# Sparse graph attention: four of 32 projections moved beside the first sort

**Profiler page.** The page is one execution under the profiler, slowest core; times in us unless marked ns, Lnnn a source line. Parts: engine busy times, 40 slices in busy tenths (PEclk is TensorE's granted clock), DMA queues, the critical chain, the costliest instruction groups (busy, mean ns, idle before and its releaser), DMA issues.

```text
span 681.0 us, 8271 instructions
## 1 busy us (share of the span) xinstructions
PE 514.9 (76%) x2353; PEld 392.7 (58%) x2353; DVE 480.3 (71%) x1149; ACT 319.8 (47%) x673; POOL 333.0 (49%) x342
## 2 busy tenths in 40 slices
PE   2899999353455467878598797998999577999990
PEld 1565565242333355657486576776877455777880
DVE  7454666745878898898977999799855799960121
ACT  1534244236364254656474343564554534555641
POOL 6100000047650446885377087888888888621113
PEclk9899999787777687878798798998999788999995
DMA  8999999999999566778375034546553344300001
GB/s 232 355 406 404 372 404 401 371 318 418 409 418 378 226 224 266 265 235 288 143 270 163 9 117 115 155 128 180 153 166 97 108 144 125 94 23 16 17 16 48
DMA packets 55968, 147.76 MB, mean 217 GB/s; under 512 B 14781, under 2 KB 29885, under 8 KB 47729
## 3 DMA queue, kind: packets, MB, share of 16 engines
q1 hardware_dynamic: 36016, 92.05, 36.1%
q0 software_dynamic: 19904, 55.16, 25.3%
HBM read 141.32 MB, written 20.97 MB: 238 GB/s over the span
## 4 chain that ended last, share of the span: by engine, by line
DVE 44%; PE 38%; issue 7%; POOL 4%; DMA 2%; ACT 2%; POOLq 1%; DVEq 0%; ACTq 0%
PE bank L1231 9%; PE bank L1134 7%; PE bank L1218 6%; PE bank L1116 6%; DVE ring L958 6%; DVE score L939 5%; DVE ring L938 5%; DVE ring L962 4%; POOL ring L535 3%; PE bank L1118 3%; DMA ring<-rec_scratch,rec 2%; DVE words_left L788 2%; DVE ring L763 2%; PE bank L1198 2%; DVE words L792 2%
## 5 line engine op out<-in xcount | busy, mean ns | idle before, releaser
L535 POOL DMA_INDIRECT ring<-rec_scratch,rec x172 | 221.3, 1287 | 52.4 <-issue 52.4
L590 ACT ACTIVATE adj_b_sb<-adj_i_sb 128x2048 bf16<-128x2048 int32 x64 | 121.8, 1905 | 112.6 <-DMA adj_i_sb<-in_adj 98.3
L1218 PE MATMUL bank<-h1T,w_sb 128*128 128x256 f32 x512 | 123.8, 394 | 9.6 <-ACT uT L664 9.6
L1231 PE MATMUL bank<-w_sb,uT 128*128 128x256 f32 x512 | 126.0, 402 | 3.2 <-ACT uT L664 3.1
L531 POOL DMA_INDIRECT ring<-rec_scratch,rec x32 | 42.2, 1320 | 156.8 <-issue 145.2
L1218 PEld LDWEIGHTS bank<-h1T,w_sb 128*128 128x128 f32 x512 | 99.4, 199 | 27.3 <-issue 13.8
L1231 PEld LDWEIGHTS bank<-w_sb,uT 128*128 128x128 f32 x512 | 101.4, 203 | 20.1 <-ACT uT L664 5.5
L1134 PE MATMUL bank<-adj_b_sb,bit_diag 128*128 128x256 bf16 x512 | 80.3, 322 | 14.1 <-DVE adj_b_sb L779 14.1
L664 ACT ACTIVATE uT<-bank,b_sb 128x256 f32<-128x256 f32 x128 | 58.0, 474 | 69.1 <-PE bank L1218 69.1
L1134 PEld LDWEIGHTS bank<-adj_b_sb,bit_diag 128*128 128x128 bf16 x512 | 59.1, 116 | 31.5 <-issue 13.4
L1116 PE MATMUL bank<-early,ring 128*128 128x512 f32 x128 | 63.0, 616 | 18.0 <-DMA early<-in_bv 12.4
(11 more groups left out here) (135 smaller groups left out, 703.5 us busy)
## 6 DMA issues: line engine op xcount, KB each, us to landing
adj_i_sb<-in_adj SPq DMA_DIRECT2D x64, 1024.0 KB, 8.6
rec_scratch<-y_sb SPq DMA_DIRECT2D x12, 384.0 KB, 9.2
ring<-in_xT SPq DMA_DIRECT2D x32, 128.0 KB, 7.8
rec_scratch<-uT SPq DMA_DIRECT2D x10, 384.0 KB, 9.7
rec_scratch<-ring SPq DMA_DIRECT2D x10, 384.0 KB, 9.7
ring<-rec_scratch,rec POOLq DMA_INDIRECT x204, 4.7
rec_scratch<-in_x SPq DMA_DIRECT2D x8, 384.0 KB, 9.0
rec_scratch<-in_x SPq DMA_DIRECT2D x2, 512.0 KB, 10.9
```

The costliest lines, as they stand in the source:

```text
L535: pool.indirect_dma_start(ring[:, u + 2 + i, :], None, kv_rows, bass.IndirectOffsetOnAxis(rec[:, s, i:i + 1], 0), bounds_check=2 * N - 1, ...
L590: nc.scalar.activation(adj_b_sb[:, i % BB, :], adj_i_sb[:, i % AB, :], ACT.Square, accum_out=row_sum[:, t, half:half + 1]).then_inc(adj_ca ...
L1218: ins = nc.tensor.matmul(ff1_ps_at(u, f), w1_sb[:, k, f * P:(f + 1) * P], h1T[:, k, :], start=k == 0, stop=k == KD - 1)
L1231: nc.tensor.matmul(ff2_bank(u, i)[:, 0:D], uT[:, f, i * P:(i + 1) * P], w2_sb[:, f, :], start=f == 0, stop=False)
```

**Starting point.**

| | before |
|---|---|
| time, median of 3 runs | 681.51 us (680.24 to 684.38) |
| the profiled execution | 682.82 us, span 681.0 us |
| TensorE busy | 514.9 us (76%) |
| VectorE busy | 480.3 us (71%) |
| ScalarE busy | 319.8 us (47%) |
| GpSimd busy | 333.0 us (49%) |
| the chain that ended last | DVE 44%, PE 38%, issue 7% |

**Task.**

```python
mask = adj.astype(jnp.float32) + jnp.eye(n, dtype=jnp.float32)
q = (h @ Wq.T + bq).reshape(n, N_HEADS, D_K)
k = (h @ Wk.T + bk).reshape(n, N_HEADS, D_K)
v = (h @ Wv.T + bv).reshape(n, N_HEADS, D_K)
scores = jnp.einsum('nhd,mhd->hnm', q, k) / jnp.sqrt(jnp.float32(D_K))
scores = jnp.where(mask[None, :, :] == 0, jnp.float32(-1000000000.0), scores)
attn = jax.nn.softmax(scores, axis=-1)
ctx = jnp.einsum('hnm,mhd->nhd', attn, v).reshape(n, D_MODEL)
attn_out = ctx @ Wo.T + bo
h1 = _layer_norm(h + attn_out, ln1_g, ln1_b)
ff = jax.nn.relu(h1 @ W1.T + b1) @ W2.T + b2
h2 = _layer_norm(h1 + ff, ln2_g, ln2_b)
```

**Patch.** Of the 32 projections 28 stay in the first ten steps. TensorE computes two of the other four ahead of the counting of classes and two ahead of the turning of the lists; VectorE takes the first two between the totals and the ranks, the other two ahead of taking the lists. Counting no longer waits for all projections: the first group's totals and places use bank 6 and its lists bank 7, which attention uses later, instead of banks 3 and 1. SyncE copies the last four tiles' x in an eleventh piece and stores their records behind the half that followed.

```diff
-    JSTEP = [range(T * a // TG, T * (a + 1) // TG) for a in range(TG)]
+
+    LEFT = 4
+    JSTEP = [range((T - LEFT) * a // TG, (T - LEFT) * (a + 1) // TG) for a in range(TG)] + [range(T - LEFT, T)]
...
         def sort_bank(g):
 
-            at, to = ((3, 1), (3, 1), (5, 5))[g]
+            at, to = ((6, 7), (3, 1), (5, 5))[g]
             return bank[at][:, 508:512], bank[at][:, 0:NCOL[g]], bank[to][:, 0:SIZE[g] * REC]
...
                 half_in(2 * a + 4)
                 for j in JSTEP[a]:
                     xT_load(j + XB)
+            for j in JSTEP[TG - 1]:
+                rec_store(j)
+            x_copy(JSTEP[TG])
             half_in(2 * TG + 3)
-            for j in JSTEP[TG - 1]:
+            for j in JSTEP[TG]:
                 rec_store(j)
             weights_in(consts_in, (wo_sb[:, :, :], woT), (w1_sb[:, :, :], w1T), (w2_sb[:, :, :], w2T))
...
-            pool.wait_ge(x_out, TG * 16)
+            pool.wait_ge(x_out, len(JSTEP) * 16)
...
             class_rows(0)
             spread_totals(0)
+            for j in JSTEP[TG][0:2]:
+                take_projection(j)
             rank_rows(0)
             turns(0)
+            for j in JSTEP[TG][2:]:
+                take_projection(j)
             take_lists(0)
...
             def count_classes(g):
                 pe.wait_ge(classed, g + 1)
-                if g == 0:
-                    pe.wait_ge(kv_taken, T)
-                    pe.wait_ge(q_taken, T)
                 pe.wait_ge(words_taken, FIRST[g] + SIZE[g])
...
             pe.wait_ge(consts_made, 2)
+            for j in JSTEP[TG][0:2]:
+                project(j)
             count_classes(0)
             place_rows(0)
+            for j in JSTEP[TG][2:]:
+                project(j)
             turn_lists(0)
...
             def turn_ctx(n):
                 pe.wait_ge(ctx_ready, n + 1)
                 wait(pe, h_ready, n - 1)
+                if n == 1:
+                    pe.wait_ge(rec_made, 1)
```

**Estimate beforehand.** TensorE and DMA were taken as both at their limit until about 121 us. Sort 7 to 8 us earlier, less about 2 us, lists 5 to 6 us; gathers and late halves nearly cancelling, 3 to 4 us gain: 678 us (669 to 687).

**Outcome.** The edit cost 1.4% of the run time.

The change makes the kernel slower: 690.38 us (688.40 to 692.77, 4 runs) against 680.88 us before, a ratio of 1.014 with a 95% interval of 1.0108 to 1.0172. The profiled execution took 689.03 us, its span is 687.3 us, that is 6.3 us over the span before; the other 3 us of the medians are not in this pair of traces.

The account below looks back on a forecast made before the run.

Parts of the forecast that it names:

- The sort would start 7 to 8 us earlier: Stage up to about 121 us: four projections free 10.4 us of TensorE, DMA work shrinks only some 6.7 us.
- The four projections hide beside the sort: Beside the sort: TensorE's part hidden; VectorE takes two projections ahead of the ranks, about 2 us on the path.
- 5 to 6 us were forecast: After the sort: the lists are ready some 5 to 6 us earlier.
- SyncE holds at the last stores: SyncE's queue: held at the last projection's store until about 131 to 133 us, next adjacency halves 3 to 8 us later.
- The gathers start 4 us earlier on a less loaded DMA: Gathers after the sort: start perhaps 4 us earlier, meeting a less loaded DMA than the one that took 11.84 us.
- These two nearly cancel: Earlier gathers against the later adjacency stream: nearly cancel, with 3 to 4 us of gain kept.
- The strongest other side: First steps: late adjacency stream holds packing 8 us, gathers gain 4, about 686 us; slower by over 1% had chance 0.13.

**Why the prediction was wrong.**

The prediction was 678 us (669 to 687) with a small gain, and the kernel took 690.38 us, 1.4% more than before.

The main cause is the fourth of the 1 MB halves of the adjacency that stand behind the constants. The first step of the pipeline packs four such halves, and that one was cast at 169.95 us instead of 154.21 us, 15.7 us late. Up to its issue it lost 7.8 us: SyncE, which issues in order, stood at the last record stores until their projections were done, so the weights and constants left 5.7 us later and then met gathers that started at 132 us instead of 144 us; the first cast waits for the constants, and it frees the buffer for this half. From issue to cast it lost another 8.0 us (18.7 us instead of 10.7 us), because it stood behind the load of the diagonal, 4096 single words that shared the DMA with the same gathers. The kernel before had slack for part of this: its first step waited for gathered rows until 164.38 us and would have taken that half 9.0 us later for nothing. 15.7 less 9.0 is 6.7 us, which is by how much the first step's lists came late, and the span grew by 6.3 us.

The runs show that the hold and the early gathers do it together. The hold of SyncE alone, put into the kernel before, made the half 9.0 us late, which was free (681.6 us beside 681.2 us). With the hold left in the changed kernel and only its gathers held until the constants had landed, the first cast was 1.5 us late, the half 6.2 us, and the kernel took 680.6 us (its weights also happened to leave 1.8 us earlier than in the changed kernel). With only the diagonal moved behind all halves the half was 7.6 us late, and the kernel took 680.6 us. With the constants ahead of the last stores the half was 1.4 us late, and the kernel took 678.8 us; that move also started the gathers 5.3 us later, so gathers at 132 us with early constants were not tried. All three kept the moved projections, the other banks and TensorE's added wait, which thus are not by themselves what costs the time.

Point by point:

- *The sort would start 7 to 8 us earlier, because the DMA, at its limit too, would hold the first stage back.* Too small: the last lists before the sort began at 110.69 us instead of 123.82 us, 13.1 us earlier. Four projections of 2.6 us are 10.4 us of that, so the DMA, at a share of 1.04 until 120 us, did not hold the stage back; the other 2.7 us were not followed up.
- *The four projections hide beside the sort, at about 2 us on the path.* Right. Adding the first two took VectorE from 118.48 to 120.40 us, and the lists of the first group were taken 12.35 us earlier (130.72 us instead of 143.07 us), 0.8 us less than the sort's start had gained; 5 to 6 us were forecast.
- *SyncE holds at the last stores, and the next halves leave 3 to 8 us later.* Right for the three halves that left first: 5.1 us (141.22 us instead of 136.12 us), with a hold that ended at 129 us and not at 131 to 133 us. The fourth half, which mattered, left 7.8 us later.
- *The gathers start 4 us earlier on a less loaded DMA.* They started 12 us earlier, at 132.47 us, when the last store had landed. The DMA was not less loaded (share 1.03 from 130 to 140 us, 1.01 to 1.09 after that): the second tile's rows were read only 5.6 us earlier.
- *These two nearly cancel, and 3 to 4 us of gain stay.* This is the step that failed. A gain on the gathers and a loss on the halves don't add. The first step waits for the later of the two, so the earlier rows were worth nothing once the words came last, and VectorE stood 12.21 us for them. And the two are not independent: on that busy DMA the earlier gathers made the late half later still: with them held it was cast 9.5 us earlier (160.41 us instead of 169.95 us).
- *The strongest other side: the adjacency stream holds the first steps by 8 us, about 686 us.* This came nearest, with 0.13 for a loss of over 1%. But it counted a delay of 8 us against 4 us of gain, where it was 15.7 us against 9.0 us of slack; that its 686 us lie near the measured time is in part luck.

What is not shown: the medians lie 9.5 us apart, the two profiled spans 6.3 us. The profiled execution before was 1.9 us over its median and the one after 1.4 us under its own; what makes single executions differ stays open. And the 12 us that the sort won were not had by the orders tried here: with both moves (constants first, diagonal last) the half comes 21 us earlier than in the changed kernel, but the gathered rows are read 7.4 us later than with the constants moved alone, and the kernel takes 679.2 us. Up to that step the one DMA has to carry both.

**What to carry to other kernels.**

Where two streams feed one step, work out which of them lands last and how much slack the other has: a gain on the one that is not last is worth nothing, and a delay is free up to its slack and then costs in full. Before work is put off behind an engine that issues in order, look at what stands behind its wait in that queue, constants and prefetches above all; a wait for late results belongs behind them. A small load of single words is not small when it stands ahead of a large one on a shared DMA; here VectorE first reads the diagonal at 467 us, and with its load moved behind the halves the kernel before took 680.1 us beside 681.1 us.

**What the runs showed of the hardware.**

The diagonal's load of 16 KB, issued right behind three halves, landed later the longer gathers ran beside it: 12.2 us after its issue in the kernel before (gathers beside it for the last 5.4 us), 16.5 us with the constants first and 16.9 us with SyncE held in the kernel before (13.5 us each), 17.6 us with the gathers held (16 us), and 22.0 us in the changed kernel (all of it). The issue of the 1 MB load behind it then kept SyncE for 3.47, 7.52, 9.05, 8.18 and 12.50 us, in that order of kernels; without the diagonal in front it was 0.33 us. The views of the DMA from 120 to 180 us count its packets, first in the changed kernel:

```profile
DMA packets 12276, 20.48 MB, mean 341 GB/s; under 512 B 6948, under 2 KB 8568, under 8 KB 11259
```

and with the diagonal last:

```profile
DMA packets 8184, 21.75 MB, mean 362 GB/s; under 512 B 2788, under 2 KB 4435, under 8 KB 6901
```

4160 small packets fewer, close to one for each of the 4096 words, and 1.27 MB more in the same 60 us. The Trainium skill's page "DMA: Bandwidth & Descriptors" (Rules for kernel authors) says that a load whose last dimension isn't contiguous becomes one descriptor per element; the trace counts packets, and those 4160 agree. The same page of the Trainium skill (Queues, rings and completion order) says that each DMA engine takes turns between its queues packet by packet, and works off one queue in ring order; the landing times above, 12.2 to 22.0 us as the gathers of the other queue overlap more, agree with it.

TensorE gained from the projections in its idle time. The 20 matmuls that turn the first group's lists took 5.21 us before, behind 5.35 us of idle time, at a mean granted clock of 0.63 (it was 0.50, the 1.2 GHz level, in the idle time). After they took 3.21 us at 1.00, the 2.4 GHz level, directly behind two projections. The first of those two paid for it: TensorE had been busy for 1.79 of the 4.5 us ahead of it, and its matmuls took 3.75 and 1.91 us at 0.50 to 0.52, the second's 1.94 and 1.03 us.
